# Rows turned by TensorE, first scores beside the rows, queries spread over the positions, ternary weights by rounding

### What is the reference?

```python
xn = layernorm(x)                                   # x: 8 x 4096 x 1024, f32
q  = xn @ Wq.T                                      # 8 heads of 256
lat = xn @ Wkv_down.T                               # 64 wide
k, v = lat @ Wk_up.T, lat @ Wv_up.T
attn = softmax(q k^T / 16) v                        # no mask
a = attn @ Wo.T

def weight_quant(w): s = 1 / clip(mean(|w|), 1e-5); return clip(round(w * s), -1, 1) / s
def act_quant(x):    s = 127 / clip(max|x|, 1e-5);  return round(x * s) / s     # by row
bitlinear(x, w) = act_quant(x) @ weight_quant(w).T
f = bitlinear(silu(bitlinear(xn, Wg)) * bitlinear(xn, Wu), Wd)      # inner 4096
return x + a + f
```

### Which lines change?

- In the start stage the normalization moves from ScalarE to GpSimd, TensorE turns the rows through PSUM, and ScalarE copies them out. Seven buffers take the loads of x instead of four.
- The weights of heads 0 and 4 (first window) and 1 and 5 (second) are folded in the start stage, those of the other four heads at positions 82 to 92. Two query products are made in the start stage, the other 30 are spread over positions 66 to 191; the queries of windows 0 to 2 go straight into their place, the rest through memory.
- The 32 score pairs of the first window run in the start stage, so the list of positions begins at 64. `LAG` goes from 76 to 72.
- Magnitudes run on ScalarE (two of three) and VectorE, at positions 156 to 735.
- The ternary weights are made by scaling, adding the rounding constant and clipping, in place, on GpSimd; the constant is taken off on GpSimd or VectorE. The down weights are handled at positions 746 to 835, before at 362 to 830.
- In the token stage the integer output of the inner activations moves from VectorE to GpSimd.

```diff
-LAG = 76
+LAG = 72
+FIRST = 64
...
-MISC_G = [(4 * i + 2, ("q", 4 + i // 4, i % 4)) for i in range(16)]
-MISC_G += [(8 * i + 5, ("mc", i)) for i in range(8)]
+
+Q_JOBS = [(1, 0), (1, 1), (2, 0), (2, 1), (0, 2), (0, 3)]
+Q_JOBS += [(ts, p) for ts in range(8) for p in range(4) if ts >= 1 and (ts, p) not in Q_JOBS]
+Q_AT = [66, 70, 74, 78, 86, 95] + [99 + 4 * i for i in range(24)]
+Q_LAST = ("q",) + Q_JOBS[-1]
+MISC_G = [(82, ("w", 2)), (84, ("w", 6)), (90, ("w", 3)), (92, ("w", 7))]
+MISC_G += [(Q_AT[i], ("q",) + Q_JOBS[i]) for i in range(30)]
+MISC_G += [(160 + 2 * i, ("mc", i)) for i in range(8)]
 MISC_G += [(64 * (n + 1) + 3, ("bias", n)) for n in range(NW)]
-MEAN_G = (79, 221, 351)
+MEAN_G = (277, 508, 740)
 MISC_G += [(MEAN_G[s], ("mean", s)) for s in range(3)]
 MISC = by_position(MISC_G)
 
 
 def abs_at(j):
     if j < 32:
-        return 2 + (j * 9) // 4
-    return 84 + 4 * (j - 32) if j < 64 else 214 + 4 * (j - 64)
-
-
-SLAB_G = [84 + 22 * s for s in range(32)]
+        return 156 + (15 * j) // 4
+    return 277 + (73 * (j - 32)) // 10 if j < 64 else 508 + (73 * (j - 64)) // 10
+
+
+SLAB_G = [283 + (146 * s) // 10 if s < 16 else 516 + (146 * (s - 16)) // 10 for s in range(32)]
+
+SLABS = [(s, half, c) for s in range(2) for half in range(2) for c in range(8)]
 
 
 def wd_tern_at(i):
-    return 362 + 15 * i
-
-
-
-MISC_OUT = by_position((g + (0 if e[0] == "q" or g >= G0 - 12 else 3), e) for g, e in MISC_G if e[0] != "mean")
-ABS_AT = by_position((abs_at(j), j) for j in range(96))
-GATE_ABS_LOAD = by_position((max(0, abs_at(j) - 6), j) for j in range(3, 32))
-ABS_LOAD = by_position((abs_at(j - 3) + 1, j) for j in range(32, 96))
-WD_TERN = by_position((wd_tern_at(i), i) for i in range(32))
-WD_LOAD = by_position((344 + 2 * i if i < 3 else wd_tern_at(i - 3) + 1, i) for i in range(32))
-TERN = by_position((SLAB_G[i] + 11 * k, (i, k)) for i in range(32) for k in range(2))
-SLAB_LOAD = by_position((66 + i if i < 2 else SLAB_G[i - 2] + 12, i) for i in range(32))
+    return 746 + (28 * i) // 10
...
-PRO = NTC + 5
+PRO = 44
+
+
+def window_pair(k):
+
+    return (k % 4, k // 4) if k < 32 else divmod(k % 32, 8)
+
+
+PAIR_AT = [max(4 * (k // 4) + 9 + k % 4, 20 + (7 * k) // 10) for k in range(32)]
 
 
 def pro_plan():
-    plan = [(h + 8, 0, ("w", h)) for h in range(NH)]
-    plan += [(4 * ts + 6, 1, ("lat", ts)) for ts in range(8)]
-    plan += [(19 + i, 2, ("q", i // 4, i % 4)) for i in range(16)]
+    plan = [(4 * ts + 7, 0, ("lat", ts)) for ts in range(8)]
+    plan += [(14, 1, ("w", 0)), (15, 1, ("w", 4)), (17, 2, ("q", 0, 0))]
+    plan += [(31, 1, ("w", 1)), (32, 1, ("w", 5)), (35, 2, ("q", 0, 1))]
+    plan += [(PAIR_AT[k], 3 + k, ("s1", k)) for k in range(32)]
...
+            def turned(tc):
+                pe.wait_ge(*g_done.at(("rows", tc)))
+                if tc >= 2:
+                    pe.wait_ge(*a_tr.at(tc - 2))
+                for dc in range(NDC):
+                    m = pe.transpose(tbank(5 + 2 * (tc % 2))[:, dc * 128:(dc + 1) * 128],
+                                     xnb[tc % 3][:, dc * 128:(dc + 1) * 128], ident[:])
+                m.then_inc(*p_tr.up(tc))
+
...
+            def pair(k1):
+
+                n = k1 // 32
+                j, c = window_pair(k1)
+                e = ("s1", k1)
                 b = slot_bank[e]
                 if slot_before[e] is not None:
                     pe.wait_ge(*slot_free(slot_before[e]))
-                if e[0] == "bias":
+                if k1 < 32:
+                    pe.wait_ge(*a_lat.at(c))
+                    if k1 == 0:
+                        pe.wait_ge(*a_q.at((0, 0)))
+                elif k1 % 32 == 0:
+                    if n == 1:
+                        pe.wait_ge(*a_q.at((0, 1)))
+                    elif n == 2:
+                        pe.wait_ge(*a_misc.at(("q", 0, 2)))
+                    else:
+                        pe.wait_ge(*d_ql[n % 3].at(n))
+                for half in range(2):
+                    r = half * LR
+                    m = pe.matmul(bank(b + half), qe(n, half)[r:r + LR, j * 128:(j + 1) * 128],
+                                  latE[half][r:r + LR, c * 512:(c + 1) * 512], start=True, stop=True)
+                m.then_inc(*p_s1.up(k1))
+
+            for it in range(PRO):
+                if 0 <= it - 2 < NTC:
+                    turned(it - 2)
+                for e in by_iter[it]:
+                    if e[0] == "lat":
+                        latents(e[1])
+                    elif e[0] == "w":
+                        if e[1] == 4:
+                            pe.wait_ge(*a_w.at(0))
+                        elif e[1] == 1:
+                            pe.wait_ge(*a_q.at((0, 0)))
+                        elif e[1] == 5:
+                            pe.wait_ge(*a_w.at(1))
+                        absorbed(e[1], bank(6)).then_inc(*p_w.up(e[1]))
+                    elif e[0] == "q":
+                        pe.wait_ge(*a_w.at(4 + e[2]))
+                        queries(e[1], e[2], bank(6)).then_inc(*p_q.up((e[1], e[2])))
+                    else:
+                        pair(e[1])
...
+            def magnitudes(j):
+                ve.wait_ge(*d_wa[j % 3].at(j))
+                ve.tensor_reduce(absum[:, j:j + 1], wsa[j % 3], axis=AX.X, op=ALU.add,
+                                 apply_absolute_value=True).then_inc(*v_abs.up(j))
+
+            def slab_out(i):
+                s, half, c = SLABS[i]
+                ve.wait_ge(*g_own.at(("whole", i, 1)))
+                o = c * NI + half * 2048 + 1024
+                ve.tensor_scalar((wg8, wu8)[s][:, o:o + 1024], wsb[i % 2][:, 1024:2048], -CM, None, op0=ALU.add,
+                                 saturate=False).then_inc(*v_out.up(i))
+
+            def down_out(i):
+                ve.wait_ge(*g_done.at(("wd", i)))
                 if i == 0:
-                    ve.wait_ge(*v_own.at(("thr", 2)))
                     ve.wait_ge(*a_misc.at(("mc", 7)))
-                else:
-                    ve.wait_ge(*v_wd.at(i - 1))
-                ve.tensor_scalar(wdl, wsa[i % 3], nthr[:, 2:3], None, op0=ALU.is_lt).then_inc(*v_own.up(("wdl", i)))
-                ve.wait_ge(*v_own.at(("wdl", i)))
-                ve.scalar_tensor_tensor(wd8[:, i * D:(i + 1) * D], wsa[i % 3], thr[:, 2:3], wdl,
-                                        op0=ALU.is_gt, op1=ALU.subtract, saturate=False).then_inc(*v_wd.up(i))
+                ve.tensor_scalar(wd8[:, i * D:(i + 1) * D], wsa[i % 3], -CM, None, op0=ALU.add,
+                                 saturate=False).then_inc(*v_wd.up(i))
...
-            def inner_out(tc, k):
-                ve.wait_ge(*a_hr.at((tc, k)))
-                if k < 3:
-                    ve.wait_ge(*v_hq.at((tc, k + 1)))
-                elif tc >= 1:
-                    ve.wait_ge(*d_ht.at(tc - 1))
-                ve.tensor_scalar(hq[:, k * 1024:(k + 1) * 1024], h32[:, k * 1024:(k + 1) * 1024], -CM, None,
-                                 op0=ALU.add).then_inc(*v_hq.up((tc, k)))
...
-                    ac.activation(xnb[tc % 3], xst[tc % 4], AF.Identity, bias=nmean[:, tc:tc + 1],
-                                  scale=rstd[:, tc:tc + 1]).then_inc(*a_xnb.up(tc))
+                tc = it - 3
+                if 0 <= tc < NTC:
+                    ac.wait_ge(*p_tr.at(tc))
+                    ac.activation(xnT_all.rearrange("pp (c t) -> pp c t", t=T)[:, :, tc * 128:(tc + 1) * 128],
+                                  tbank(5 + 2 * (tc % 2)).rearrange("pp (c t) -> pp c t", t=128), AF.Copy).then_inc(
+                        *a_tr.up(tc))
...
+            def rows(tc):
+                gp.wait_ge(*v_nm.at(tc))
+                if tc >= 3:
+                    gp.wait_ge(*p_tr.at(tc - 3))
+                in_turn(("rows", tc))
+                gp.tensor_scalar(xnb[tc % 3], xst[tc % 7], rstd[:, tc:tc + 1], nmean[:, tc:tc + 1], op0=ALU.mult,
+                                 op1=ALU.add).then_inc(*g_done.up(("rows", tc)))
...
+            def rounded(w, s, name):
+
+                gp.tensor_scalar(w, w, wscl[:, s:s + 1], CM, op0=ALU.mult, op1=ALU.add).then_inc(*g_own.up(("round", name)))
+                gp.wait_ge(*g_own.at(("round", name)))
+                return gp.tensor_scalar(w, w, CM + 1.0, CM - 1.0, op0=ALU.min, op1=ALU.max)
+
             def ternary(i, k):
                 s, half, c = SLABS[i]
-                if k == 0:
+                if k == 1:
                     gp.wait_ge(*d_wb[i % 2].at(i))
-                if i == 0 and k == 0:
-                    for tc in range(NTC - 3, NTC):
-                        gp.wait_ge(*d_xn[tc % 3].at(tc))
-                    gp.wait_ge(*p_q.at((7, 3)))
-                if k == 0 and c == 0 and half == 0:
-                    gp.wait_ge(*v_own.at(("thr", s)))
+                if i == 0 and k == 1:
+                    gp.wait_ge(*p_misc.at(Q_LAST))
+                if k == 1 and i % 16 == 0:
+                    gp.wait_ge(*v_own.at(("wscl", s)))
                 in_turn(("tern", i, k))
```

(143 more changed lines are left out.)

289 lines of the change are left out of this document (143 added, 146 removed).

### What does the profiler show before the change?

How to read it: one execution, slowest core, us unless ns; L and a number is a source line. 1 busy time by engine, 2 the same in 40 slices (tenths; PEclk the granted TensorE clock), 3 DMA queues, 4 the chain that set the end, 5 groups by cost and what they waited for, 6 DMA issues and landing times.

```text
span 2993.4 us, 53832 instructions; the slowest of 8 cores (2966.8 to 2993.4 us)
## 1 busy us (share of the span) xinstructions
PE 2557.4 (85%) x15686; PEld 1059.2 (35%) x15686; DVE 2157.4 (72%) x2962; ACT 1720.2 (57%) x2514; POOL 1027.4 (34%) x1156
## 2 busy tenths in 40 slices
PE   0266888888888899999999999999899998999998
PEld 0121222222222344444444444444344443444443
DVE  2234676788886778777777877777787787877763
ACT  1355898656567655555555555555565555555531
POOL 2112789977996122122222222121122221212210
PEclk7588899878899899999999999999999999999999
DMA  9977687333332677777887767877687897778652
GB/s 169 206 191 208 192 219 218 113 91 94 99 101 68 108 149 141 134 135 140 156 151 133 133 137 139 149 149 139 131 141 146 150 146 135 134 138 154 134 102 67
DMA packets 968362, 421.79 MB, mean 141 GB/s; under 512 B 921616, under 2 KB 923152, under 8 KB 963984
## 3 DMA queue, kind: packets, MB, share of 16 engines
q1 hardware_dynamic: 930832, 298.53, 53.6%
q0 software_dynamic: 37248, 119.82, 14.6%
HBM read 180.91 MB, written 25.21 MB: 69 GB/s over the span
## 4 chain that ended last, share of the span: by engine, by line
PE 50%; DVE 17%; issue 15%; ACT 9%; DMA 5%; SPq 2%; POOL 1%; DVEq 1%; ACTq 0%; POOLq 0%
PE psF L737 11%; PE psF L703 9%; PE psF L713 8%; DVE smf L885 6%; PE psF L762 6%; PE psF L773 5%; PE psF L800 4%; PE psF L817 3%; PE psF L786 3%; DVE smf L998 3%; ACT stg L1138 2%; DMA w<-Wq 2%; ACT ptb L1112 2%; ACT stg L1144 2%; DVE stg L939 2%
## 5 line engine op out<-in xcount | busy, mean ns | idle before, releaser
L1112 ACT ACTIVATE ptb<-psF,smf 128x1024 bf16<-128x1024 f32 x640 | 712.6, 1114 | 743.6 <-DVE smf L885 735.2
L885 DVE TENSOR_REDUCE smf<-psF 128x1 f32<-128x1024 f32 x640 | 778.7, 1217 | 128.5 <-PE psF L800 127.4
L998 DVE TENSOR_REDUCE smf<-psF 128x2 f32<-128x1024 f32 x384 | 461.1, 1221 | 198.2 <-PE psF L817 193.3
L713 PE MATMUL psF<-w,xr 128*128 128x512 fp8e4 x2048 | 532.8, 382 | 25.2 <-DVE stg L928 24.7
L737 PE MATMUL psF<-w,stg 128*128 128x512 fp8e4 x1984 | 505.3, 390 | 30.3 <-DVE stg L928 30.2
L703 PE MATMUL psF<-w,xr 128*128 128x512 fp8e4 x2048 | 530.9, 380 | 0.0
L1165 ACT ACTIVATE ptb<-psF 128x512 bf16<-128x512 f32 x768 | 418.7, 617 | 170.9 <-PE psF L762 166.2
L1291 POOL TENSOR_TENSOR osb<-osb,smf 128x260 f32<-128x260 f32 x160 | 101.9, 637 | 963.0 <-ACT osb L1126 962.6
L762 PE MATMUL psF<-tb,lat_b 65*128 65x512 bf16 (+1 forms) x768 | 321.7, 423 | 15.7 <-ACT ptb L1165 15.0
L928 DVE SCALAR_TENSOR_TENSOR stg<-stg,psF 128x512 f32<-128x512 f32 x256 | 175.2, 685 | 219.4 <-ACT stg L1138 218.7
L773 PE MATMUL psF<-ptb,latv_b 128*128 128x512 bf16 x768 | 312.5, 422 | 8.0 <-ACT tb L1101 3.8
(11 more groups left out here) (106 smaller groups left out, 2341.5 us busy)
## 6 DMA issues: line engine op xcount, KB each, us to landing
stg<-WdT SPq DMA_DIRECT2D x64, 512.0 KB, 4.7
xr<-x POOLq DMA_DIRECT2D x33, 512.0 KB, 4.9
stg<-x SPq DMA_DIRECT2D x32, 512.0 KB, 5.3
stg<-WgT POOLq DMA_DIRECT2D x32, 512.0 KB, 5.5
stg<-WgT POOLq DMA_DIRECT2D x16, 1024.0 KB, 7.7
stg<-WuT SPq DMA_DIRECT2D x32, 512.0 KB, 6.1
stg<-WuT POOLq DMA_DIRECT2D x16, 1024.0 KB, 6.8
stg<-x POOLq DMA_DIRECT2D x31, 512.0 KB, 6.1
```

The lines of the kernel that those rows point to most:

```text
L713: m = pe.matmul(fbank(up_use(u)), xqT[tc % 2][:, dc * 128:(dc + 1) * 128], wu8[:, dc * NI + isl * 512: dc * NI + (isl + 1) * 512], start=( ...
L885: ve.tensor_reduce(negu[:, v % 32:v % 32 + 1], bank(slot_bank["unit", v], 2), axis=AX.X, op=ALU.max, negate=True).then_inc(*v_unit.up(v))
L998: ve.tensor_reduce(mx[n % 2].rearrange("pp (x c) -> pp c x", c=8)[:, c, j * 2: j * 2 + 2], bank(slot_bank["s1", k1], 2).rearrange("pp (h k ...
L1112: ac.activation(pr[r % 3][:, o:o + 1024], bank(slot_bank["unit", v], 2), AF.Exp, bias=negu[:, v % 32:v % 32 + 1]).then_inc(*a_unit.up(v))
```

### How long did it take before?

| | us |
|---|---|
| median of 3 runs | 3007.8 (2985.8 to 3153.32) |
| the profiled execution's own time | 2994.97 |
| its span on the slowest core | 2993.4 |
| TensorE busy | 2557.4 (85%) |
| VectorE busy | 2157.4 (72%) |
| ScalarE busy | 1720.2 (57%) |
| GpSimd busy | 1027.4 (34%) |

### What was expected?

Three stretches were priced, with TensorE setting the pace of the late token work (over 90% busy): -139 + 70 - 30 + 40 - 6 = -65 us from the profiled 2995 us, so 2930 us, range 2875 to 2985 us.

### Did it help?

Change in run time: -4.7%.

| | before | after |
|---|---|---|
| median of the runs | 2997.7 us | 2855.5 us |
| ratio of after to before | | 0.953 (0.946 to 0.960) |
| span of the profiled execution | 2993.4 us | 2847.9 us |
| mean granted clock by core | 0.934 to 0.943 | 0.956 to 0.966 |
| TensorE, VectorE busy | 2557.4, 2157.4 us | 2506.8, 2065.4 us |

A forecast was written before the change was run, and what follows sets the result against it.

The forecast's parts named there:

- the boundary: From position 746 on: 32 down weights at 2.9 us each on GpSimd hold VectorE and the first gate back, 40 us lost.
- the start: Up to the first exponential over keys: it comes at 160 us instead of near 299 us, 139 us less.
- the middle: Stretch of exponentials over keys: query and small products add about 70 us, less disturbance of VectorE gives 30 us back.
- the last 20 and all behind them: Last exponentials and token work: 40 us lost at the boundary, 6 us gained late by the integer output's move.
- its term for the ternary weights: Middle: thinner magnitudes and shorter GpSimd passes (2.9 us towards 1.19 us) disturb VectorE less, 30 us back.
- The second term of the middle: Among the exponentials: thirty query products, four weight products and eight small ones, at 0.23 us a matmul, add about 70 us.
- The late stage: Token work: integer output moves from VectorE to GpSimd; TensorE sets the pace, so only 6 us gained.

### Why was the prediction right in its direction and wrong in its size?

The prediction said faster, 2930 us, by 65 us of the profiled execution, within 2875 to 2985 us. The kernel takes 2855.5 us, ratio 0.953 (0.946 to 0.960), and the profiled spans differ by 145.5 us. The direction and the price of the boundary were right, and the start gained 21 us more than forecast; the middle, which was to cost 40 us, gained 31 us, and that is 71 of the 80.5 us by which the sum missed.

| stretch | predicted | measured in the two traces |
|---|---|---|
| start, until the first exponential over keys | -139 us | -160 us (299.3 to 138.9) |
| middle, all but the last 20 exponentials | +40 us | about -31 us (670 to 639) |
| the last 20 and all behind them | +34 us | about +46 us |
| sum | -65 us | -145.5 us |

**The main cause of the gain is the shorter start: it gave 160 us, more than the 145.5 us that were left at the end.** In the traces the statistics of the last row tile start at 99.3 us instead of 184.2, so the rows are done 85 us sooner, and from there to the first exponential it takes 40 us instead of 115, so 75 us less. Three of the things that make it were undone or made alone. With the rows turned by the transposing DMA again, the first exponential came at 184.3 us instead of 138.9 and the kernel's ratio to the one before was 0.969 (0.964 to 0.974) instead of 0.953: turning by TensorE is worth 45 us, the largest part that a run shows. The Trainium skill, VectorE: DVE Perf Modes, section The three transpose paths, gives 390 ns for a 128x128 bf16 block by TensorE and 1309 ns by the DMA's crossbar, and the section Rules for kernel authors advises TensorE where PSUM will do. The runs agree in direction only: row tiles of eight such blocks came every 3.0 us with TensorE and every 4.1 us with the DMA, while eight times 1309 ns would be 10.5 us (an estimate from that page); the 4.1 us measured decide. Writing GpSimd's constants early, in the kernel before alone, moved the first exponential by 20.5 us (ratio 0.993, 0.989 to 0.996): it takes away most of one 42.6 us wait in the queue that also loads x. Making the 32 pairs of the first window beside the rows gave 13 us. These three make 79 us, if they add, since they were measured in different kernels; the other 81 us were not isolated by a run. What the traces show of them: from 199 to 299 us the kernel before made 39 pairs, 16 query products and some 31 magnitudes, with TensorE 61% and VectorE 46% busy, while 32 pairs with nothing beside them took 37 us. The query products and magnitudes that left this stretch, where no engine was full, went to one in which the exponentials run anyway. The run with the pairs behind the rows bounds this part: it takes 66 us from the last row tile's statistics to the first exponential, where the kernel before, with its pairs behind the rows too, takes 115. So at most some 49 us go with the products, the magnitudes and the queries' way through memory, and turning by TensorE has a part in them (with the DMA this piece took 51 us instead of 40). The rest lies in the rows, where half of Wq loaded instead of all, seven buffers for x instead of four and the normalization on GpSimd could each have a part; none was tested.

**The step that failed is the middle, and first its term for the ternary weights: they were given 30 us, through GpSimd's slow passes, and nothing for VectorE's own comparisons, where most was saved.** The prediction let GpSimd's slow comparisons (2.9 us a pass) disturb VectorE. With gate, up and down weights made by rounding in the kernel before, at nearly the same positions and nothing else changed, the ratio was 0.984 (0.977 to 0.990), 50 us. The stretch from the first exponential to the last fell by 65 us, from 680 to 615. That is about what the kernel after shows: its middle is 31 us shorter although the query products added 37 us, so 68 us came from elsewhere. Two stretches of 160 exponentials each took 247 us instead of 307 us, at clock 0.99 and 0.95 instead of 0.81 and 0.87. With only gate and up weights so made it was 0.999 (0.996 to 1.003), although GpSimd's busy time in those stretches was halved (262 to 127 us). That run did free VectorE of the disturbance, 0.6 us on each down tile (3.1 us for its two passes, then 2.5), but it also gave VectorE 32 new passes of 0.75 us, and VectorE's busy time in those stretches stayed (253, then 249 us). The gain comes with the down weights, from VectorE: two dependent passes of 3.1 us a tile became one of 0.9 us, and VectorE was busy for 218 us. Of the 2.2 us saved a tile, GpSimd's disturbance can account for 0.6. VectorE's maxima (1.22 us per pair) free the score banks that TensorE needs next; TensorE's waits for them fell from 41 us (33 us with only gate and up rounded) to 12 us. What the disturbance by GpSimd is worth with no new work on VectorE was not tested.

The clock is part of this term, and the prediction used it without pricing it. In the kernel before the granted clock was 0.81 and 0.87 from 546 to 853 us, an average of the levels 2.4 and 1.2 GHz, with TensorE busy 83% of the time. With all three matrices rounded, the same 1000 matmuls kept TensorE busy for 220 us instead of 255, and its idle time fell from 52 to 27 us: of the 60 us, 35 came in busy time, at the higher clock, and 25 in idle time. That the waits for VectorE are also why the clock was low is suggested by the traces (0.81 to 0.87 where these waits are 41 and 33 us, 0.95 and 0.99 where they are 12 us), and isolated by none. In the kernel after, the stretches with as many exponentials, from 414 to 670 us, were at 1.00 and 0.88. The prediction expected stretches of different clock to come together near 116 exponentials per 100 us; the kernel after reached 134 (160 in 119 us).

**The second term of the middle that failed: the query products were priced as if TensorE were full at a fixed clock.** With some smaller products they were to add 70 us, 0.23 us for every matmul. The stretch that took them in grew by 37 us (112 to 149 us for the first 124 exponentials). With seven of eight of these matmuls left out of the kernel after, the kernel was about 25 us faster (ratio 0.945, 0.940 to 0.949, against 0.953, 0.946 to 0.960; the profiled spans differ by 13 us), where full price is 48 us (210 matmuls at 0.23 us). In that stretch it was 24 us: TensorE's busy time fell by 34 us and its idle time grew by 9 us. The matmuls that were left took longer (those of the scores with keys on the partitions 415 ns instead of 391) at a granted clock of 0.93 and 0.94 instead of 0.97 and 1.00. So idle time took in some of the products, and by the traces the higher clock that came with them paid another part.

**The boundary came as predicted.** The prediction said that the down weights, 2.9 us each on GpSimd in the last positions, would hold back the first token products by 40 us. In the trace of after, tiles that follow each other at once come mostly every 3.0 us (passes of 1.6 and 1.0 us with 0.2 us before each), others later, when a load is late or other work of GpSimd lies between; the last 20 exponentials take 47 us instead of 10, and TensorE waits 36 us in one piece. No run removed it, so its price at the end is the trace's. This is what of the rounding's gain is given back: with the rounding at the old positions, from 362 on, in the kernel before, the last 20 exponentials took 11 us.

**The late stage** was to gain 6 us from the integer output's move to GpSimd. From the last exponential to the end the kernel takes 2023 us, before 2014 us. VectorE's work there fell (from 551 to 526 us in 700 us), but TensorE was busy 652 of 700 us, before 654: an engine that doesn't set the pace was relieved. What the 9 us are was not tested.

### What carries over to other kernels?

Before work is charged to a full engine, ask how full it really is in that stretch and at which clock: where TensorE had been busy 84% of the time at clock 0.89, the added matmuls cost about half of their full price. Price an elementwise job by what stands behind it in its engine's order: replacing 3.1 us by 0.9 us on the engine whose maxima free the banks was worth 50 us, and halving the work of its neighbour was worth nothing while that engine's own busy time stayed. When a run is to show that a cause doesn't matter, look whether its edit puts other work on the same engine. And when deferred work is pressed into the last positions before a new stage, follow which engine's next job waits behind it.

### What did the runs show of the hardware?

- VectorE's `tensor_scalar`, a comparison over a 128x1024 f32 tile, took 1414 ns on average while GpSimd was about 85% busy, and 870 ns with GpSimd 43% busy. The Trainium skill, SBUF — State Buffer, section Who interferes with whom, states that such an operation in a two-port mode and GpSimd exclude each other; the two numbers agree. The kernel after shows it pass by pass, in both directions. GpSimd's scaling took 1.62 us when VectorE's pass had started just before it, and 1.12 us when nothing had; VectorE's pass, 0.69 us by itself, took 1.37 us when GpSimd's had started first (start and length in us, engine, line):

```profile
807.55 0.69 DVE L946 TENSOR_SCALAR w<-stg 128x1024 fp8e4<-128x1024 f32 x1 [3.65 <-POOL stg L1328]
807.61 1.62 POOL L1326 TENSOR_SCALAR stg<-stg,smf 128x1024 f32<-128x1024 f32 x1 [0.17 <-POOL stg L1328]
816.55 1.12 POOL L1326 TENSOR_SCALAR stg<-stg,smf 128x1024 f32<-128x1024 f32 x1 [0.17 <-POOL stg L1328]
816.85 1.37 DVE L946 TENSOR_SCALAR w<-stg 128x1024 fp8e4<-128x1024 f32 x1
```

- The same GpSimd instruction over 128x1024 took 2.9 us as a comparison from f32 to bf16, and 1.05 to 1.25 us as scale-and-add or clip from f32 to f32. The narrower output is not the reason: adding and multiplying from f32 to bf16 took 1.05 us too.
- Leaving the query matmuls out lowered the granted clock from 0.97 and 1.00 to 0.93 and 0.94 in the two parts of the stretch, and gave back 24 us, less than the 34 us by which TensorE's busy time fell.
